# Opening the second mixture of experts by batches, with its routing between the first expert's activations, in a four-layer cross-attention decoder

**Profile.** How to read it: one execution, slowest core, us unless ns; L and a number is a source line. 1 busy time by engine, 2 the same in 40 slices (tenths; PEclk the granted TensorE clock), 3 DMA queues, 4 the chain that set the end, 5 groups by cost and what they waited for, 6 DMA issues and landing times.

```text
span 1465.6 us, 23062 instructions
## 1 busy us (share of the span) xinstructions
PE 1329.3 (91%) x7138; PEld 1088.5 (74%) x7138; DVE 1030.5 (70%) x2191; ACT 794.9 (54%) x1978; POOL 670.7 (46%) x675
## 2 busy tenths in 40 slices
PE   6987999998899999977899889999988899999994
PEld 3545888885587877766788567888877788888884
DVE  7786655655877877656655667878788877776754
ACT  6744222223566666743222467777777677787341
POOL 1010555552344434315532245556657676666444
PEclk9997999999999999988999999999999999999997
DMA  6221555461100000010110198000020000105283
GB/s 219 93 87 47 162 184 170 159 211 59 66 8 29 1 16 1 1 43 18 41 46 26 51 297 253 1 1 15 30 94 29 30 30 29 59 16 193 73 290 117
DMA packets 68433, 120.80 MB, mean 82 GB/s; under 512 B 6836, under 2 KB 36168, under 8 KB 67819
## 3 DMA queue, kind: packets, MB, share of 16 engines
q1 hardware_dynamic: 66075, 115.33, 24.2%
q0 software_dynamic: 2256, 4.22, 0.8%
HBM read 82.53 MB, written 38.96 MB: 83 GB/s over the span
## 4 chain that ended last, share of the span: by engine, by line
PE 65%; DVE 17%; issue 7%; ACT 6%; POOL 3%; DMA 2%; POOLq 0%; DVEq 0%; SPq 0%; ACTq 0%
PE ps L1363 9%; PE ps L1491 8%; PE ps L1464 7%; PE ps L1442 7%; PE ps L1509 6%; PE ps L1307 5%; PE ps L1377 5%; PE ps L1474 4%; PE ps L1169 4%; PE ps L1453 3%; PE ps L1323 2%; POOL urs L922 2%; DVE usum L2859 2%; DVE nmax L2884 1%; DMA rows_out<-tile_y,tile_to 1%
## 5 line engine op out<-in xcount | busy, mean ns | idle before, releaser
L929 POOL TENSOR_TENSOR probs<-probs,prec 128x512 f32<-128x512 f32 x192 | 202.1, 1053 | 324.0 <-DVE prec L2891 323.8
L2080 ACT ACTIVATE probs<-ps,nmax 128x256 f32<-128x256 f32 x384 | 178.6, 471 | 217.3 <-DVE nmax L2884 217.1
L1491 PE MATMUL ps<-probs_t,v_tok 128*128 128x256 f32 x768 | 199.9, 383 | 0.2 <-ACT ob L2099 0.2
L1464 PE MATMUL ps<-k_feat,q_feat 128*128 128x256 f32 x768 | 198.0, 380 | 1.9 <-ACT q_feat L2071 1.9
L922 POOL TENSOR_TENSOR urs<-uve,neg_half 128x4 f32<-128x4 f32 x136 | 136.9, 1007 | 58.8 <-DVE uve L2860 48.2
L2884 DVE TENSOR_REDUCE nmax<-ps 128x2 f32<-128x512 f32 x192 | 131.6, 686 | 28.5 <-PE ps L1464 25.6
L1464 PEld LDWEIGHTS ps<-k_feat,q_feat 128*128 128x128 f32 x768 | 137.0, 191 | 16.1 <-issue 2.7
L1474 PEld LDWEIGHTS ps<-ident,probs 128*128 128x128 f32 x768 | 93.2, 141 | 66.2 <-issue 36.5
L1491 PEld LDWEIGHTS ps<-probs_t,v_tok 128*128 128x128 f32 x768 | 132.3, 192 | 10.6 <-ACT probs_t L2089 0.4
L1474 PE MATMUL ps<-ident,probs 128*128 128x128 f32 x768 | 117.2, 275 | 22.4 <-ACT probs_t L2089 21.9
L2089 ACT ACTIVATE probs_t<-ps 128x512 f32<-128x512 f32 x192 | 115.2, 600 | 3.4 <-PE ps L1474 3.4
(11 more groups left out here) (405 smaller groups left out, 3632.7 us busy)
## 6 DMA issues: line engine op xcount, KB each, us to landing
rows_in<-zero_rows SPq DMA_DIRECT2D x3, 5160.0 KB, 37.3
tile_w<-in_l3f_w SPq DMA_DIRECT2D x21, 385.5 KB, 6.7
w<-in_l1f_w SPq DMA_DIRECT2D x24, 256.0 KB, 5.1
spread_w<-we_dram SPq DMA_DIRECT2D x16, 384.0 KB, 3.7
kv_cross<-kv_out SPq DMA_DIRECT2D x20, 256.0 KB, 2.0
kv_first<-kv_out SPq DMA_DIRECT2D x16, 256.0 KB, 2.0
spread_w<-we_dram SPq DMA_DIRECT2D x16, 256.0 KB, 4.1
w<-in_l2f_w SPq DMA_DIRECT2D x8, 512.0 KB, 3.5
```

What stands on the lines that cost most here:

```text
L929: pool.tensor_tensor(p3, p3, spread(prec[g % 3][:, :], [P, TB, S]), ALU.mult)\
L1464: mm = pe.matmul(ps[g % 2][:, j * S:(j + 1) * S], q_feat[:, h, j * P:(j + 1) * P], k_feat[:, kv, :], start=True, stop=True)
L1491: mm = pe.matmul(ps[6][:, 0:S], v_tok[:, tb, kv * P:(kv + 1) * P], probs_t[g % 2][:, tb, :], start=tb == 0, stop=tb == TB - 1)
L2080: ins = act_e.activation(probs[g % 4][:, j, :], ps[g % 2][:, j * S:(j + 1) * S], ACT.Exp, bias=nmax[g % 3][:, j:j + 1], accum_out=psums[g ...
```

**Starting point.**

| | us |
|---|---|
| median of 3 runs | 1471.78 |
| lowest, highest | 1471.51, 1474.49 |
| the profiled execution's own time | 1467.28 |
| its span | 1465.6 |
| PE (TensorE) busy | 1329.3 (91%) |
| DVE (VectorE) busy | 1030.5 (70%) |
| ACT (ScalarE) busy | 794.9 (54%) |
| POOL (GpSimd) busy | 670.7 (46%) |

**Computes.**

```python
def _L2_ffn_ref(x, router_logits, gating_einsum, linear, per_expert_scale, router_scale):
    TOP_K = 2
    G, S, F = x.shape
    E = router_logits.shape[-1]
    H = linear.shape[1]
    k = TOP_K
    dtype = x.dtype
    var = jnp.mean(jnp.square(x.astype(jnp.float32)), axis=-1, keepdims=True)
    router_input = x * jax.lax.rsqrt(var + 1e-06).astype(dtype)
    root_size = jax.lax.rsqrt(jnp.array(F, dtype=dtype))
    router_input = router_input * root_size * router_scale.astype(dtype)
    logits = jnp.einsum('gsd,de->gse', router_input, router_logits.astype(dtype))
    logits32 = logits.astype(jnp.float32)
    probs = jax.nn.softmax(logits32, axis=-1)
    _, choices = jax.lax.approx_max_k(logits32, k=k)
    indicator = jax.nn.one_hot(choices, E, dtype=probs.dtype).sum(axis=-2)
    renorm = jnp.sum(indicator * probs, axis=-1, keepdims=True)
    renorm = jnp.where(renorm > 0.0, renorm, 1.0)
    weights = probs / renorm
    x_flat = x.reshape((-1, F))
    batch_size = G * S
    choices_flat = choices.ravel()
    xs_order = choices_flat.argsort()
    xs_reverse_argsort = xs_order.argsort()
    xs_indices = jnp.repeat(jnp.arange(batch_size), k)[xs_order]
    sorted_xs = x_flat[xs_indices, :]
    choices_oh = jax.nn.one_hot(choices, num_classes=E, dtype=jnp.int32)
    tokens_per_expert = jnp.sum(choices_oh, axis=(0, 1, 2))
    combine_weights = (choices_oh.astype(jnp.float32) * jnp.expand_dims(weights, axis=2)).sum(axis=-1).astype(weights.dtype)
    w_gate = jnp.transpose(gating_einsum, (0, 3, 1, 2)).reshape(E, F, 2 * H)
    gate_out = jax.lax.ragged_dot(sorted_xs, w_gate.astype(dtype), group_sizes=tokens_per_expert)
    gate_out = gate_out.reshape(gate_out.shape[0], 2, H)
    activation = jax.nn.gelu(gate_out[:, 0, :]) * gate_out[:, 1, :]
    expert_outputs = jax.lax.ragged_dot(activation, linear.astype(dtype), group_sizes=tokens_per_expert)
    expert_indices = jnp.repeat(jnp.arange(E), tokens_per_expert, total_repeat_length=expert_outputs.shape[0])
    expert_outputs = expert_outputs * per_expert_scale.astype(expert_outputs.dtype)[expert_indices, None]
    out = expert_outputs[xs_reverse_argsort].reshape((G, S, k, -1))
    out = jnp.einsum('blkd,blk->bld', out, combine_weights, preferred_element_type=out.dtype)
    return out

def _L3_ffn_ref(x, wa, rg, rgb, rw1, rb1, rw2, rb2, sg, sgb, sw1, sb1, sw2, sb2):
    B, S, D, F, E, SH, K = (2, 256, 256, 128, 16, 2, 2)

    def _experts_all(x, g, gb, w1, b1, w2, b2):
        """Run every expert in the stack on every token.
        x: [b,s,d]; g,w1: [e,d,f]; w2: [e,f,d] -> out [b,s,e,d].
        Expert: w2( gelu(gated(x)) * w1(x) ). torch GELU default = exact erf.
        """
        y = jax.nn.gelu(jnp.einsum('bsd,edf->bsef', x, g) + gb, approximate=False)
        y = y * (jnp.einsum('bsd,edf->bsef', x, w1) + b1)
        return jnp.einsum('bsef,efd->bsed', y, w2) + b2
    aff = jax.nn.sigmoid(jnp.einsum('bsd,de->bse', x, wa))
    topk_p, topk_i = jax.lax.top_k(aff, K)
    topk_p = topk_p / jnp.sum(topk_p, axis=-1, keepdims=True)
    combine = jnp.sum(jax.nn.one_hot(topk_i, E, dtype=x.dtype) * topk_p[..., None], axis=2)
    routed = jnp.einsum('bsed,bse->bsd', _experts_all(x, rg, rgb, rw1, rb1, rw2, rb2), combine)
    shared = jnp.sum(_experts_all(x, sg, sgb, sw1, sb1, sw2, sb2), axis=2)
    return x + shared + routed

...
x = x + jnp.tanh(g_xattn[2]) * _L2_xattn_ref(_layernorm(x), ctx_2048, ...)
x = x + jnp.tanh(g_ffn[2]) * _L2_ffn_ref(_layernorm(x), ...)
x = x + jnp.tanh(g_xattn[3]) * _L3_xattn_ref(_layernorm(x), ctx_2048, ...)
x = x + jnp.tanh(g_ffn[3]) * _L3_ffn_ref(_layernorm(x), ...)
return x
```

**Change tried.** Three things are changed together.

1. The layer norm ahead of L2F is taken by batches of 2 tiles, as those of the other stages are. Moments and shifts of the first three batches, their normalising on ScalarE, their transposes, copies and high and low parts are laid into steps 54 to 68 of the attention L2X; the fourth batch follows the attention. The root mean square is computed from the variance and the scale of the layer norm, with no second set of moments. The mask of the best two is computed after the first expert's unit 1, the exponential and the weights after units 1 and 2, and TensorE waits for nothing of the routing before the first `second`. After the attention TensorE runs 8 small matmuls that compute nothing of use (`keep_clock`).
2. GpSimd splits the first weights of an expert in pieces of 512 columns in place of 1024, the first expert's ahead of the root mean square's power, and the low part of the next attention's output weights in 8 pieces of 512 columns, spread behind two pairs of experts, in place of one of 4096.
3. A row of L3F carries the weights of its two choices (ROW grows from 258 to 260 elements). In the tile loop VectorE picks the weight of the tile's expert (two more small operations per tile), and ScalarE, in place of VectorE, copies the result out of PSUM with that weight as scale, one tile later in the order. The final adds are 8 plain adds of 512 columns in place of 16 multiply-adds of 256, and their rows come by 8 loads in place of 4.

```diff
-FIRST_LN, LAST_LN = 4, 5
+FIRST_LN, SECOND_LN, LAST_LN = 4, 5, 6
...
-ROW = D + 2
+ROW = D + 4
...
                 for i in range(4):
                     sp.wait_ge(y_put[i], 16 * ((TILES + 3 - i) // 4))
-                for i in range(4):
-                    sp.dma_start(got[i][:, :, :, :], rows_out[2 * i * P * CHOICES:2 * (i + 1) * P * CHOICES, :].rearrange(
-                        "(j p k) d -> p j k d", j=2, k=CHOICES)).then_inc(got_loaded(i)[0], 16)
+                for t in range(NT):
+                    sp.dma_start(got[t // 2][:, t % 2, :, :], rows_out[t * P * CHOICES:(t + 1) * P * CHOICES, :].rearrange(
+                        "(p k) d -> p k d", k=CHOICES)).then_inc(got_loaded(t)[0], 16)
...
-            def ln_scale():
-
-                for half in range(2):
-                    tiles = slice(half * NT // 2, (half + 1) * NT // 2)
-                    n_ln[0] += 1
-                    pool.wait_ge(ln_var, n_ln[0])
-                    pool.tensor_tensor(rstd[:, tiles], var_eps[:, tiles], neg_half[:, 0:NT // 2],
-                                       ALU.pow).then_inc(ln_rstd, 1)
+            def root_mean_square():
+
+                n_ln[0] += B
+                pool.wait_ge(ln_var, n_ln[0])
+                pool.tensor_tensor(rrec[:, :], var_eps[:, :], neg_half[:, 0:NT], ALU.pow).then_inc(ln_rstd, B)
...
-                    st.mark(pool.tensor_tensor(w13_hi[slot][:, 0:n13], w13[slot][:, raw13],
-                                               ones_col[:, :].to_broadcast([P, n13]), ALU.mult))
-                    st.wait()
-                    pool.tensor_tensor(w13_lo[slot][:, 0:n13], w13[slot][:, raw13],
-                                       w13_hi[slot][:, 0:n13].bitcast(F32), ALU.subtract).then_inc(s["w13_split"], 1)
+                    for at0 in range(0, n13, HALF):
+                        here = slice(at0, at0 + HALF)
+                        raw = slice(raw13.start + at0, raw13.start + at0 + HALF)
+                        st.mark(pool.tensor_tensor(w13_hi[slot][:, here], w13[slot][:, raw],
+                                                   ones_col[:, :].to_broadcast([P, HALF]), ALU.mult))
+                        st.wait()
+                        low = pool.tensor_tensor(w13_lo[slot][:, here], w13[slot][:, raw],
+                                                 w13_hi[slot][:, here].bitcast(F32), ALU.subtract)
+                    low.then_inc(s["w13_split"], 1)
...
                     first(0, 0)
+                    first_split()
                     first(0, 1)
                     pair(0)
-                begun()
-                with pool.Fori(1, f.E // 2 - 1) as i:
-                    st.enter(i - 1, 4)
-                    first(i, 1)
-                    pair(i)
-                    st.leave(f.E // 2 - 2)
+                if apart:
+                    with pool.Fori(1, f.E // 2 - 1) as i:
+                        st.enter(i - 1, 3 + n13 // HALF)
+                        first(i, 1)
+                        pair(i)
+                        st.leave(f.E // 2 - 2)
+                else:
+                    for i in range(1, f.E // 2 - 1):
+                        first(i, 1)
+                        pair(i)
+                        after_pair(i)
                 first(f.E // 2 - 1, 1)
...
-            def low_output(raw_o, part=slice(0, HEADS), n=1):
+            def low_output(raw_o, part, n):
                 pool.wait_ge(lw["wo_hi"], n)
-                pool.tensor_tensor(w_low["o"][:, part, :], raw_o[:, part, :], w_high["o"][:, part, :].bitcast(F32),
-                                   ALU.subtract).then_inc(lw["wo_lo"], 1)
+                return pool.tensor_tensor(w_low["o"][:, part, :], raw_o[:, part, :],
+                                          w_high["o"][:, part, :].bitcast(F32), ALU.subtract)
+
+            def low_self(i):
+
+                for h in range(8 * (i - 1), 8 * i, 2):
+                    low = low_output(wsets[1]["o"], slice(h, h + 2), 1)
+                if i == 2:
+                    low.then_inc(lw["wo_lo"], 1)
 
             split_weights(L1F)
             part_scales(B)
-            run(attention(L2X))
-            ln_scale()
-            ln_scale()
-            split_weights(L2F, lambda: low_output(wsets[1]["o"]))
+            def scales_second(t):
+
+                if t == 57:
+                    part_scales(3)
+
+            run(attention(L2X, scales_second))
+            part_scales(1)
+            split_weights(L2F, root_mean_square, low_self)
 
             part_scales(B)
...
-            def turn(tok, ready, values):
-                for half in range(2):
-                    turn_half(tok, half, ready, values[half])
...
-            def logits(w, E):
-                for t in range(NT):
+            def logits(w, E, first, last):
+                for t in range(first, last):
                     for kb in range(KB):
                         mm = pe.matmul(ps[4][:, t * E:(t + 1) * E], h_feat[:, kb, t * P:(t + 1) * P], w[:, kb, :],
                                        start=kb == 0, stop=kb == KB - 1)
-                mm.then_inc(logits_ready, 1)
+                if last == NT:
+                    mm.then_inc(logits_ready, 1)
...
-            logits(wg2, 8)
+            first_late = begin_late(FIRST_LN, h_tok)
+
+            def toward_l2f(t):
+
+                first_late(t)
+                if t in (62, 63, 64):
+                    b = t - 62
+                    if b == 0:
+                        pe.wait_ge(at["l2x"]["raw_ready"], len(L2X.normed))
+                    turn_part(SECOND_LN, b, h_tok, quantised, (SECOND_LN - 1) * B + b + 1, ps[2 + b % 2])
+
+            run(attention(L2X, toward_l2f))
+            pe.wait_ge(part_out, SECOND_LN * B + 3)
+            logits(wg2, 8, 0, 3 * TB)
+            keep_clock(8, 6)
+            turn_part(SECOND_LN, 3, h_tok, quantised, SECOND_LN * B, ps[5])
+            pe.wait_ge(part_out, SECOND_LN * B + 4)
+            logits(wg2, 8, 3 * TB, NT)
             experts(L2F)
...
+                        if isinstance(e, int):
+                            beside(u)
...
+            def second_copy(b, bank):
+
+                act_e.wait_ge(part_turned, SECOND_LN * B + b + 1)
+                act_e.activation(part(h_feat, b), two(bank), ACT.Copy).then_inc(part_out, 1)
+
+            def second_high(b, source):
+
+                act_e.activation(part(h_hi, b), source, ACT.Copy).then_inc(h_hi_ready, 1)
+
             def high_self(t):
 
                 late(t)
+                if t in (58, 60, 61):
+                    centre_part(SECOND_LN, (58, 60, 61).index(t), h_tok)
+                if t in (63, 64, 65):
+                    second_copy(t - 63, ps[2 + (t - 63) % 2])
+                if t in (65, 66, 67):
+                    b = t - 65
+                    act_e.wait_ge(part_out, SECOND_LN * B + b + 1)
+                    second_high(b, part(h_feat, b))
...
-            copy_turned(h_feat, h_hi)
-            router(8, ACT.Exp, 2)
+            centre_part(SECOND_LN, 3, h_tok)
+            second_copy(3, ps[5])
+            second_high(3, two(ps[5]))
             act_e.wait_ge(layer_done, 5)
             act_e.wait_ge(lw["wo_in"], 64)
-            act_e.activation(w_high["o"][:, :, :], wsets[1]["o"][:, :, :], ACT.Copy)\
-                .then_inc(lw["wo_hi"], 1)
-            experts(L2F)
+            act_e.activation(w_high["o"][:, :, :], wsets[1]["o"][:, :, :], ACT.Copy).then_inc(lw["wo_hi"], 1)
+
+            def router_second(u):
+
+                if u == 1:
+                    router(8, ACT.Exp, 2)
+
+            experts(L2F, router_second)
...
+            def tile_out(j):
+
+                s = fs["l3f"]
+                act_e.wait_ge(s["y_ready"], YR + j + 1)
+                act_e.wait_ge(s["prod_done"], GU + j + 1)
+                if j >= 4:
+                    act_e.wait_ge(y_put[j % 4], 16 * (j // 4))
+                act_e.activation(tile_y[j % 4][:, :], ps[6 + j % 2][:, 0:D], ACT.Copy, scale=tile_wt[:, j:j + 1])\
+                    .then_inc(s["y_added"], 1)
+
+            for j in range(TILES + 3):
                 if j < TILES:
                     tile_copy(j)
-                if j:
+                if 1 <= j <= TILES:
                     tile_gelu(j - 1)
+                if j >= 3:
+                    tile_out(j - 3)
...
+                for q, dst in ((0, msk), (1, we)):
                     link(v.tensor_tensor(dst[:, :, 0:E], it, idxf[:, :, q:q + 1].to_broadcast(shape), ALU.is_equal))
-                link(v.tensor_tensor(msk[:, :, 0:E], msk[:, :, 0:E], lgx[:, :, 0:E], ALU.add))
...
+            def second_low(b):
+
+                v.wait_ge(h_hi_ready, B + b + 1)
+                v.wait_ge(part_out, SECOND_LN * B + b + 1)
+                here = (slice(None), slice(None), slice(b * S, (b + 1) * S))
+                v.tensor_tensor(h_lo[here], h_feat[here], h_hi[here].bitcast(F32), ALU.subtract).then_inc(h_split, 1)
...
+                        between(n)
...
```

(163 more changed lines are left out.)

30 lines of the change are left out of this document (5 added, 25 removed).

**Forecast.** TensorE's waits at the opening of the second mixture were taken as the bound. Beginning 10 us earlier, plus 2 us off the final adds less 1 us for added routing, takes 11 us from 1471.8: 1461 us, range 1453 to 1468.

**Effect.** The kernel now needs 1.7% less time.

The changed kernel took 1447.14 us (median of 4 runs, 1444.95 to 1449.34) beside 1472.4 us of the kernel before (4 runs, 1471.51 to 1474.49): ratio 0.9826, 95% interval 0.9806 to 0.9847, 25.3 us less.

A forecast was written before the change was run, and what follows sets the result against it.

The forecast's parts named there:

- 10 us earlier: Second mixture (L2F): effective begin at 665 us after the change, against 675.0 us before.
- The first unit at about 657 us: Opening of L2F: attention's end at 648.4 us, weights' load of 3.5 us and two split halves let TensorE start.
- 3 us were allowed: End of the attention before L2F: work laid into its last steps costs 3 us, so it ends at 648.4 us.
- The split was put at 4.9 us: GpSimd's split of the first weights, ahead of the first unit: two halves at 2.45 us each.
- as if without a stall: L2F in the kernel before: 808.3 us end and 133.3 us for eight experts give a stall-free begin at 675.0 us.
- The 8 us: L2F after the change: 8 us for slow TensorE clock at the start, mask between units and remaining pipeline stalls.
- smaller pieces hold VectorE up for shorter times: GpSimd's work in L2F: shorter hold-ups of VectorE, counted within the 8 us of allowance, with no separate size.
- The mechanism of the routing: Opening of L2F before the change: routing holds the first expert's up product back to 675.48 us.
- The change to the last mixture: Last mixture: final adds 2 us less, of which 1 us goes to operations added to its routing.
- The slower way: Last mixture's tile loop: ScalarE's queue adds 0.5 us to each of 31 tiles, 15.5 us, giving 1476 us; slower: 0.04.

The follow-up runs named there:

- part 3 alone: Kernel before with only weights in the rows, ScalarE's copies out of PSUM, 8 plain final adds and 8 loads: 1472.64 us, ratio 0.9982.

**Why the prediction was wrong in size and right in sign.**

The forecast was 1461 us with a range of 1453 to 1468 us; the kernel took 1447.1 us, 25.3 us less than before, where 11 us were forecast. The time lies below the range, and the term that failed is the stage of the second mixture: 10 us earlier was forecast, 21.0 us was measured. The main cause of the gain is that TensorE waits less, and runs less at half clock behind its waits, at the opening of that mixture. Its first matmul came 11.2 us earlier (655.73 us for 666.91 us), and from it to the last matmul of the stage 2.6 us were lost in place of 12.4 us: 21.0 us of the 25.3. Undoing parts showed who brings what. With GpSimd's pieces put back as they were, the last add of the stage came 8.0 us later; with the pieces alone in the kernel before it came 9.2 us earlier, and that kernel was 11.9 us faster over the whole (7.7 to 16.3 us in the interval). The other 12 to 13 us of the stage are the opening: batches, routing between the activations, and the first split ahead of GpSimd's power, together. With the routing alone put ahead again the last add came 5.0 us later. How the remaining 7 to 8 us share out between the batches, the order of split and power, and the small matmuls that compute nothing was not tried. Whole times show less than the traces: read beside the kernel before of the same set, the pieces put back cost 2 to 6 us and the routing put ahead 1 to 4.5 us.

Point by point:

- "The first unit at about 657 us" was right, also in what it waits for: the end of the attention, the weights' load, and GpSimd's split. It was 655.73 us. The attention ended only 1.15 us later where 3 us were allowed. The split was put at 4.9 us, with the low part's 2.45 us taken for the high part as well; the high part took 1.89 us before, and the four pieces took 5.2 us after. Together that is 1.3 us.
- The begin "as if without a stall" of the kernel before was read wrong, and this step failed first. The eight experts' 133.3 us were taken off 808.3 us, where the chain of waits leaves TensorE for the adds. But the chain leaves at the tokens that the next stage needs first; TensorE went on with the same expert until 812.64 us. The right figure was 679.3 us, not 675.0 us, and 4.4 us of old stalls were not counted.
- The 8 us taken off the changed kernel for a slow clock, the mask between the units and stalls were 2.6 us, and this term is the largest miss, 5.4 us. TensorE ran at a granted clock of 0.52 (1.2 GHz) from 656 to 660 us and at 1.00 after it, and waited 0.19 us for the mask. The 12 us of stalls before were treated as something that mostly stays.
- Why they did not stay was in the trace of before. One operation of GpSimd, 9.49 us long, ran beside two operations of VectorE that take 0.68 us each alone; the two took 8.12 and 2.38 us, the first until GpSimd's operation had ended, and TensorE stood still for 4.82 us and began again at half clock. The prediction named the effect (smaller pieces hold VectorE up for shorter times) and gave it no price of its own. With that one operation alone put back in the changed kernel the last add came 6.6 us later and the kernel took 5.3 us more than the changed one beside it.
- The mechanism of the routing was only half seen. It was taken as time that moves behind the first units. It also got shorter: its cast took 2.06 us beside GpSimd's split of weights and 0.20 us behind it. Put ahead of the first expert again, it delayed the first product from 661.29 to 666.32 us.
- The change to the last mixture (weights in the rows, ScalarE's copies, plain final adds) was put at 1 us. Alone on the kernel before it measured 0.18% less, 2.7 us, with 0.9 to 4.4 us in the interval. The slower way, a tile loop held up by ScalarE, did not show.
- From the last add of the mixture to the last add of the next attention another 2.1 us went away (552.0 to 549.9 us), which the prediction did not have. In the kernel before and in that with part 3 alone, TensorE's granted clock is low in three neighbouring stretches of 5 us early in that attention (0.86, 0.80 and 0.66 in the first), in the changed kernel in two (0.94 and 0.72); the first two kernels also have one of 0.66 about 5 us into it, and the changed one does not. That goes along with the 2.1 us; that it is their cause was not tried. It belongs to no one part: the stretch took 550.2 us with GpSimd's pieces alone in the kernel before, and 549.9 us in the changed kernel with the pieces put back.

The sum of these terms, 11 forecast, 1.3, 4.4, 5.4, 1.7 for part 3 and 2.1, is 25.9 us beside 25.3 us measured. That the two agree so well is in part luck, as the terms come from different executions. What it holds for the whole rests on medians, since the last 100 us of the program vary: with the same code there, 99.7 us in one trace and 109.4 us in another.

The Trainium skill bears on the long operation. Its page GPSIMD Engine Reference, section 1 Specifications, says that GpSimd's SBUF interfaces are shared with VectorE, with contention for instructions of VectorE that run in a 2-port mode or read two SBUF inputs. This case agrees for the low part, which reads two SBUF inputs (0.68 us alone, 8.12 us for the first one held), and for the product of PSUM and one SBUF input, which kept its 0.69 us beside the same GpSimd operation.

**What to carry to other kernels.**

Price a long GpSimd operation by what VectorE does beside it: in these traces the VectorE operations that it held ended only when the GpSimd operation did. So cut it into pieces no longer than the slack of the chain that VectorE carries (here 512 columns, 1.3 us in the median and 1.75 us at most), or put it where that chain has no work; the second was not tried alone. When a stage's stall-free begin is worked out from its end, take the end from the last instruction of the engine, not from where the chain of waits leaves it. And when a change removes the releasers of a stall, list those stalls one by one with their times, and don't carry a share of them over as a general allowance.

**What the runs showed of the hardware.**

- A VectorE operation of 128x512 with both inputs in SBUF took 8.12 us and 8.83 us beside one GpSimd operation of 128x4096 (9.49 and 9.06 us) that had started first; alone it takes 0.68 us. It ended 0.5 us behind the GpSimd operation. Beside pieces of 128x512 (1.3 us) such operations took 1.55 and 1.62 us. A product with one input in PSUM took 0.69 us beside the long one. Some small operations on SBUF were held too: a cast of 128x64 took 2.06 us for 0.20 us, and ended with the GpSimd operation beside it. Others were not: a reduction of 128x64 took 0.22 us beside GpSimd's split.
- The cut costs GpSimd little. A high and a low part of 1024 columns took 1.89 and 2.34 us in the kernel before, 4.2 us; in two pieces they took 1.04, 1.27, 1.49 and 1.27 us, 5.1 us, in the changed one. The piece of 1.49 us ran beside two operations of VectorE with both inputs in SBUF; the other high part took 1.04 us.
- Idle time of TensorE costs more than itself: behind the 4.82 us of idle time its matmuls of 512 columns started 0.43 us apart, as at the start of the stage, and 0.23 us apart before it. The first 16 took 5.51 us, where 16 at the full clock take 3.6 us.
